# Layer 0 around a selective scan: work moved between TensorE, VectorE and GpSimd, and the normalisation put ahead of z

### What is the reference?

```python
left, right = split(x, 2)
right = silu(bn(conv1x1(right, cv1_w)))
xh, z = split(right @ in_proj_w.T, 2)              # 128 channels each
xh = silu(depthwise3x3(xh, dw_w) + dw_b)           # nine taps
xs = [rows, columns, rows reversed, columns reversed] of xh
delta = softplus(dts(xs) + dt_b)                   # B, C also from xs
h = exp(delta * A) * h + (delta * u) * B           # scan over 4096 tokens
y = sum(h * C) + D * xs                            # 4 directions, 16 states
yc = layernorm(sum of the four y) * ln_g + ln_b
xr = silu(bn((yc * silu(z)) @ out_proj_w @ cv_w))
l = relu(c3(relu(bn(c2(relu(bn(c1(bn(silu(bn(left @ cv2)))))))))))   # c1, c2: 3x3
out = shuffle(silu(bn(concat(l, xr) @ cv3_w))) + x
```

### Which lines change?

A third depthwise tap goes to TensorE. All four groups of c1 run beside the scan, in steps 0 to 3, then c2 in steps 4 to 7 and c3 a step later each. VectorE makes the three adds of the first delta behind chunk 4 of the depthwise convolution. The stores of u get a semaphore for each chunk, and the order of the projections is interleaved so that the first depthwise chunk starts after the first projections. Behind the scan the eight adds come first, then the normalisation of both halves, then z, then the last product by z.

```diff
-DWPE = 2
+DWPE = 3
+        def dw_bank(j):
+            return F_BANK + j if j < 2 else j % 2
 # SyncE: u stored by chunks
-                sp.wait_ge(dw_up, b * NCH + 4)
+                sp.wait_ge(dw_up, b * NCH + 2)
                 store_xh(0)
-                store_xh(1)
...
-                for n in range(DRING - 1):
-                    load_dub(0, n)
+                load_dub(0, 0)
                 sp.wait_ge(lo_up, s0 + 2)
                 stack(2, LO, 0)
+                for n in range(1, DRING - 1):
+                    load_dub(0, n)
+                sp.wait_ge(dw_up, b * NCH + 4)
+                store_xh(1)
+                sp.wait_ge(dw_up, b * NCH + 6)
+                store_xh(2)
                 sp.wait_ge(dw_up, (b + 1) * NCH)
-                store_xh(2)
+                sp.dma_start(U[1], XC[:, 0:CL]).then_inc(u_in[1], 16)
                 store_xh(3)
 # TensorE: order ahead of the scan
-                for g in (0, 1, 2):
-                    right(g)
+                right(0)
+                right(1)
                 in_xh(0)
+                depthwise(0)
+                right(2)
+                in_xh(1)
                 right(3)
-                in_xh(1)
-                depthwise(0)
+                depthwise(1)
+                in_xh(2)
                 left(0)
                 left(1)
...
-                depthwise(3)
-                c1(0)
+                depthwise(5)
                 pe.wait_ge(xb_up, s0 + 1)
                 rows_b(0, XH[:, 0:CL])
...
-                c1(1)
 # TensorE: beside the scan
-                    if st < 2:
-                        ins = conv(P1, w("c1"), 2 + st, F_BANK, taps)
+                    if st < 4:
+                        ins = conv(P1, w("c1"), st, F_BANK, taps)
-                    elif st < 6:
+                    elif st < 8:
 # TensorE: behind the scan (z came first, then each half of the normalisation)
+                centred(0)
+                meaned(0)
+                centred(1)
+                meaned(1)
+                for n in range(NCH):
+                    in_z(n)
 # ScalarE: squares, Ln and Exp of both halves, then
                 nc.scalar.preload_act_table_set(SILU)
+                for n in range(NCH):
+                    g, odd = divmod(n, 2)
+                    act.wait_ge(z_mm, b * NCH + n + 1)
+                    nc.scalar.activation(parity(Z, g, odd), rows(PS[:, n % 4, :]), ACT.Silu).then_inc(z_up, 1)
 # GpSimd
-                small(s0)
-                big(s0)
-                delta(s0)
                 delta_u(XH[:, 0:CL], s0)
 # VectorE
                 for j in range(NCH):
                     depthwise(j)
+                    if j == 4:
...
+                        nc.vector.tensor_tensor(TE, TE, TU, ALU.add).then_inc(small_up, 1)
...
+                        nc.vector.tensor_tensor(TX, TX, TL, ALU.add).then_inc(big_up, 1)
...
+                        nc.vector.tensor_tensor(DL, TX, TE, ALU.add).then_inc(dl_up, 1)
...
-                        if first and n in (0, 4):
-                            dve.wait_ge(xc_out if n else xh_out, (b + 1) * NC * 16)
+                        if first and n < NC:
+                            dve.wait_ge(xh_out[n], (b + 1) * 16)
+                        if first and n == NC:
+                            dve.wait_ge(xc_out, (b + 1) * NC * 16)
```

More of the change, by code:

```diff
@@ L188, in layer0 @@
         xr_mm, xr_up, o_mm, o_up = sem("xr_mm"), sem("xr_up"), sem("o_mm"), sem("o_up")
-        xh_out, xc_out = sem("xh_out"), sem("xc_out")
+        xh_out, xc_out = [sem("xh_out%d" % i) for i in range(NC)], sem("xc_out")
         u_in = [sem("u_in%d" % i) for i in range(2)]
@@ L284, in store_xh @@
                 def store_xh(c):
-                    sp.dma_start(UD[0, :, c * CL:(c + 1) * CL], XH[:, c * CL:(c + 1) * CL]).then_inc(xh_out, 16)
-                sp.wait_ge(dw_up, b * NCH + 4)
+                    sp.dma_start(UD[0, :, c * CL:(c + 1) * CL], XH[:, c * CL:(c + 1) * CL]).then_inc(xh_out[c], 16)
+                sp.wait_ge(dw_up, b * NCH + 2)
                 store_xh(0)
-                store_xh(1)
                 sp.wait_ge(hi_up, s0 + 1)
@@ L295, in image @@
                 sp.wait_ge(du_out, (s0 + 2) * 16)
-                for n in range(DRING - 1):
-                    load_dub(0, n)
+                load_dub(0, 0)
                 sp.wait_ge(lo_up, s0 + 2)
                 stack(2, LO, 0)
+                for n in range(1, DRING - 1):
[4 more added lines that the diff above has]
+                store_xh(2)
                 sp.wait_ge(dw_up, (b + 1) * NCH)
-                store_xh(2)
+                sp.dma_start(U[1], XC[:, 0:CL]).then_inc(u_in[1], 16)
                 store_xh(3)
-                sp.dma_start(U[1], XC[:, 0:CL]).then_inc(u_in[1], 16)
                 for c in range(NC):
@@ L313, in step @@
                             if c == 0 and k < 2:
-                                sp.wait_ge(xc_out if k else xh_out, (b + 1) * NC * 16)
+                                sp.wait_ge(xc_out if k else xh_out[3], (b + 1) * (NC * 16 if k else 16))
                             else:
@@ L462, in depthwise @@
                     pe.wait_ge(xh_up, b * NCH + rows_for(j) + 2)
-                    if j < 2:
-                        pe.wait_ge(r_up, b * NGR + j + 5)
-                    else:
+                    if 2 <= j < 4:
+                        pe.wait_ge(r_up, (b + 1) * NGR + 2)
+                    if j >= 4:
                         pe.wait_ge(dw_acc, (b * NCH + j - 2) * DWV + 1)
                     for t in range(DWV, 9):
-                        ins = nc.tensor.matmul(PS[:, j % 2, :], w("dw_pe", (t - DWV) * P, P), tap(j, t),
+                        ins = nc.tensor.matmul(PS[:, dw_bank(j), :], w("dw_pe", (t - DWV) * P, P), tap(j, t),
                                                start=(t == DWV), stop=(t == 8))
                     ins.then_inc(dw_mm, 1)
[L473 to L476, removed]
                 def beside(st, n, s):
@@ L482, in beside @@
                     pe.wait_ge(lo_up, s + 3)
-                    if st < 2:
-                        ins = conv(P1, w("c1"), 2 + st, F_BANK, taps)
+                    if st < 4:
+                        pe.wait_ge(bn0_up, (b + 1) * NGR)
+                        ins = conv(P1, w("c1"), st, F_BANK, taps)
                         if n == 15:
                             ins.then_inc(c1_mm, 1)
-                    elif st < 6:
+                    elif st < 8:
                         pe.wait_ge(c1_up, (b + 1) * NGR + 2)
-                        ins = conv(P2, w("c2"), st - 2, F_BANK, taps)
+                        ins = conv(P2, w("c2"), st - 4, F_BANK, taps)
                         if n == 15:
@@ L500, in beside_taken @@
                 def beside_taken(st):
[L501 to L506, removed]
+                    if 1 <= st <= 4:
+                        pe.wait_ge(c1_up, b * NGR + st + 2)
+                    if 5 <= st <= 8:
+                        pe.wait_ge(c2_up, b * NGR + st - 2)
+                    if 6 <= st <= 9:
+                        pe.wait_ge(c3_up, b * NGR + st - 3)
                 pe.wait_ge(o_up, b * NCH + 2)
-                for g in (0, 1, 2):
-                    right(g)
+                right(0)
+                right(1)
                 in_xh(0)
+                depthwise(0)
+                right(2)
+                in_xh(1)
                 right(3)
-                in_xh(1)
-                depthwise(0)
+                depthwise(1)
+                in_xh(2)
                 left(0)
                 left(1)
-                in_xh(2)
-                depthwise(1)
+                depthwise(2)
+                in_xh(3)
+                depthwise(3)
                 left(2)
                 left(3)
-                in_xh(3)
-                depthwise(2)
+                depthwise(4)
                 pe.wait_ge(dw_up, b * NCH + 2)
                 halves(WDT[:, 0:P], XH[:, 0:CL]).then_inc(arg_mm, 1)
-                depthwise(3)
-                c1(0)
+                depthwise(5)
                 pe.wait_ge(xb_up, s0 + 1)
                 rows_b(0, XH[:, 0:CL])
-                depthwise(4)
-                depthwise(5)
+                depthwise(6)
+                depthwise(7)
                 pe.wait_ge(bb_up, s0 + 1)
                 rows_c(0, XH[:, 0:CL])
-                depthwise(6)
-                c1(1)
-                depthwise(7)
                 pe.wait_ge(cb_up, s0 + 1)
@@ L541, in _ @@
                 pe.wait_ge(dw_up, (b + 1) * NCH)
-                pe.wait_ge(c1_up, b * NGR + 4)
+                pe.wait_ge(l_up, (b + 1) * NGR + 2)
                 pe.wait_ge(s_in[0], (b * (STEPS // 2) + 1) * 192)
@@ L577, in step @@
                             add_y(n // 4 - 1, k, c, s)
-                        if n == 12 and 3 <= c * NDIR + k < 7:
-                            c3(c * NDIR + k - 3, s)
-                        if n >= 13 and c * NDIR + k < 6:
```

(106 more changed lines are left out.)

### What does the profiler show before the change?

How to read it: one execution, slowest core, us unless ns; L and a number is a source line. 1 busy time by engine, 2 the same in 40 slices (tenths; PEclk the granted TensorE clock), 3 DMA queues, 4 the chain that set the end, 5 groups by cost and what they waited for, 6 DMA issues and landing times. The chain is left out here.

```text
span 6839.2 us, 67622 instructions
## 1 busy us (share of the span) xinstructions
PE 4931.9 (72%) x17668; PEld 1953.4 (29%) x17668; DVE 5242.5 (77%) x4636; ACT 3589.8 (52%) x6117; POOL 4058.0 (59%) x2155
## 2 busy tenths in 40 slices
PE   6666666666656666656666665987779989989987
PEld 2221112221112221112221111434444443344435
DVE  7999987999996999996999996464555652289953
ACT  5665656666656666655666664454551126522252
POOL 5988974988882988982988981220005540057720
PEclk8887878887878887877888877897889999999998
DMA  5777763777773777772777773000000000000006
GB/s 159 180 180 180 180 157 113 182 180 178 180 174 104 183 180 178 182 177 89 188 181 180 181 175 107 1 0 7 0 7 1 0 10 0 0 1 0 0 3 247
DMA packets 218571, 756.93 MB, mean 111 GB/s; under 512 B 32640, under 2 KB 33024, under 8 KB 211072
## 3 DMA queue, kind: packets, MB, share of 16 engines
q1 hardware_dynamic: 217984, 753.19, 42.7%
q10 hardware_dynamic: 256, 0.07, 0.0%
HBM read 633.46 MB, written 67.11 MB: 102 GB/s over the span
## 5 line engine op out<-in xcount | busy, mean ns | idle before, releaser
L931 POOL TENSOR_TENSOR l_R<-l_R 128x1024 f32<-128x1024 f32 x1024 | 2392.5, 2357 | 334.4 <-DMA l_R<-l_du 294.0
L1041 DVE TENSOR_TENSOR_SCAN l_PS<-l_PS,l_HL,l_R 128x1024 f32<-128x1024 f32 x896 | 2107.2, 2352 | 202.0 <-ACT l_PS L747 108.7
L396 PE MATMUL l_PS<-l_S,l_SEL 96*128 96x512 bf16 x2048 | 756.2, 458 | 1380.5 <-ACT l_HL L760 1242.4
L747 ACT ACTIVATE l_PS<-l_PS,l_A 128x512 f32<-128x512 f32 x2048 | 1268.5, 658 | 882.4 <-PE l_PS L396 882.4
L1047 DVE TENSOR_TENSOR l_R<-l_PS,l_R 128x1024 f32<-128x1024 f32 x896 | 1097.4, 1225 | 31.0
L396 PEld LDWEIGHTS l_PS<-l_S,l_SEL 96*128 96x128 bf16 x2048 | 138.1, 103 | 2175.3 <-ACT l_HL L760 1917.5
L426 PE MATMUL l_PS<-l_R,l_W 128*32 128x512 f32 x4096 | 614.1, 727 | 20.0 <-DVE l_R L1047 20.0
L367 PE MATMUL l_PS<-l_R,l_W 128*128 128x512 f32 x1024 | 589.3, 705 | 12.3 <-ACT l_MID L735 9.6
L1734 POOL TENSOR_TENSOR l2f_H<-l2f_PR 128x512 f32<-128x512 f32 x128 | 161.8, 1264 | 713.4 <-DVE l2f_PR L1817 707.8
L2047 POOL TENSOR_TENSOR l3a_H<-l3a_SQ 128x512 f32<-128x512 f32 x128 | 274.7, 2146 | 458.9 <-DVE l3a_SQ L2147 458.9
L760 ACT COPY l_HL<-l_PS 128x1 f32<-128x1 f32 x896 | 144.4, 161 | 463.8 <-DVE l_R L1047 461.9
(11 more groups left out here) (350 smaller groups left out, 8556.0 us busy)
## 6 DMA issues: line engine op xcount, KB each, us to landing
l_R<-l_du SPq DMA_DIRECT2D x1024, 512.0 KB, 6.4
l_du<-l_R SPq DMA_DIRECT2D x64, 512.0 KB, 2.9
l_R<-l_u SPq DMA_DIRECT2D x56, 512.0 KB, 9.6
l3f_XN<-w SPq DMA_DIRECT2D x26, 1024.0 KB, 13.8
l_R<-xT SPq DMA_DIRECT2D x8, 2048.0 KB, 7.8
l_u<-l_R SPq DMA_DIRECT2D x32, 512.0 KB, 4.9
l_S<-l_HI SPq DMA_DIRECT2D x256, 64.0 KB, 2.3
l_S<-l_MID SPq DMA_DIRECT2D x256, 64.0 KB, 5.4
```

Of the source, the lines that this page charges most:

```text
L396: nc.tensor.matmul(PS[:, 2 * (n % 2) + h, :], SEL[0:96, r * P:(r + 1) * P], S[:, k % 2, q, h * CH:(h + 1) * CH], start=True, stop=True).th ...
L747: ins = nc.scalar.activation(bank, bank, ACT.Exp, scale=A[:, k * NG + g:k * NG + g + 1])
L931: nc.gpsimd.tensor_tensor(DBU[n % BRING], DUB[n % DRING], BB[k % 2], ALU.mult).then_inc(dbu_up, 1)
L1041: nc.vector.tensor_tensor_scan(to[:, ::turn], h[:, ::turn], DBU[n % BRING][:, ::turn], HL[:, k * NG + g:k * NG + g + 1], ALU.mult, ALU.add ...
```

### How fast was the old version?

| what | value |
|---|---|
| the profiled execution, its own time and its span | 6841.1 us, 6839.2 us |
| busy over the span: PE, DVE, ACT, POOL | 72%, 77%, 52%, 59% |
| 94 to 322 us, inside the first scan: DVE busy of 228 | 212.01 us |
| 1010 to 1136 us, between two scans: DVE, ACT, POOL busy of 126 | 77.70, 87.25, 21.70 us |
| one square (L873), Ln (L877), Exp (L880), z activation (L868), mean | 597, 675, 630, 597 ns |
| one ScalarE table load | 1283 ns |
| one 128x1024 product on VectorE (L1047), mean | 1225 ns |
| first delta's three adds on GpSimd (L911, L916, L922) | 2.38, 2.81, 2.65 us |

### Did it help?

Faster: a run takes 0.89% less time than it did.

The changed kernel takes 6776.06 us (median of four runs, 6768.82 to 6789.95) where the kernel before takes 6837.36 us beside it: ratio 0.9911, 95% interval 0.9890 to 0.9932, faster by 61 us or 15 us per image. The profiled execution is one of 6769.33 us, with a span of 6767.4 us. Beside the last set of runs one execution of the kernel before took 8618.17 us at a granted clock of 0.543, and it is left out of the times and ratios there.

The account below looks back on a forecast made before the run. Between scans nothing overlaps: about 129 us per image, with VectorE and ScalarE in turn setting the end. Savings of 11 and 12 us, 23 us in each of four images, make 92 us, less 6 us: 6750 us, range 6722 to 6788.

Parts of the forecast that it names:

- Behind the scan: From the first add to the first output projection, 36.8 us would become 26 us, so 11 us saved per image.
- the part of it laid ahead of the scan: The stretch before the first scan would gain 13 us, counted as 12 us per image because other waits hold the scan.
- Ahead of the scan, the chain on VectorE: The 55.3 us depthwise chain would lose 6.3 us of taps and some 5 us of sharing; three adds bring 3.7 us.
- Sharing with GpSimd: VectorE taps running beside GpSimd's adds cost about 8 us in all; some 5 us of that would go.
- Waits for TensorE, 3 us, go: In the stretch ahead of the scan, 3 us of waits for TensorE would go with the convolutions.
- The earlier start: Ahead of the scan, an earlier first depthwise chunk would give 2.5 us.
- From the chain to the scan: Of 13 us gained ahead of the scan, 12 us were counted, as delta and the tables would still hold it.
- the first scan's wait of 7.58 us for stores of u: This wait would shrink, but the last part of delta and the tables would hold the scan nearly as long.
- the 6 us deducted: Taken off the 92 us gain for two more groups of the convolution beside the scan.
- The way to the other side: Convolution and late loads lengthen each of 64 scan steps by 1.7 us, costing 109 us: 6855 us; slower 0.04.

### Why was the prediction right in sum and wrong in half of it?

The main cause of the measured gain is the new order behind the scan: with that alone the kernel took 6795.68 us, 43 us less than before, and with everything but that it took 6838.29 us, the same as before (ratio 0.9997, interval 0.9987 to 1.0006). The whole change measured 6776.06 us and, in a second set of runs, 6787.90 us. The prediction of 6750 us, range 6722 to 6788, had the direction; the gain of 86 us was too large, and the part of it laid ahead of the scan, 12 us per image, did not come.

- **Behind the scan: right.** Forecast was 26 us from the first add to the first output projection, 11 us saved. The trace has 1035.95 - 1009.23 = 26.7 us instead of 36.8. Over the same stretches ScalarE's busy time fell from 23.30 to 19.72 us (21 were said), two table loads of 1.28 us among what went, and its idle time from 13.6 to 7.1 us (5 were said): the second half of the normalisation no longer waits for adds that stand behind the first half's products. With what follows, the stretch to the first residual add became 12.1 us shorter per image, 48 us in four. How much of it is the order of the adds, of z or the table loads was not tried apart.

- **Ahead of the scan, the chain on VectorE: the terms were near, one was wrong.** The tap moved to TensorE took 8 x 0.78 = 6.2 us out. Sharing with GpSimd fell from 45.2 - 48 x 0.78 = 7.8 us to 33.8 - 40 x 0.78 = 2.6 us, 5.2 where 5 was said; the three adds brought 3.7 us in, as said. "Waits for TensorE, 3 us, go" was wrong: three waits came, 1.95 and 1.67 us for the second and third chunk's products and 1.47 us for ScalarE's part of delta. The earlier start was real (2.5 us), but the second chunk's products did not come early enough to match it. The chain became 6 us shorter here, 7 in the mean of four images.

- **From the chain to the scan: the step that failed.** The prediction took an earlier end of VectorE's chain to be an earlier scan, and counted 12 of 13 us; it did not follow ScalarE's queue. The scan's start hangs on ScalarE's last activation, before through the stores of u that wait for it, now through the table load and the exponential behind it. Counted from the first tap that came no earlier: 1135.41 - 1078.32 = 57.1 us before, 1117.95 - 1061.13 = 56.8 us after. The reason is TensorE's order. The last depthwise product waits until VectorE takes up the sixth chunk, that chunk now stands behind the three adds of delta, and the product for C stands behind that depthwise product. ScalarE lost 5.20 us at the copy of C and had all three parts of delta and the activations of four chunks still to do. With the product for C put ahead of the last depthwise product the first scan began 5.4 us behind the chain instead of 10.8, and the kernel took 6757.72 us.

- **The burst of stores: not in the prediction.** It foresaw that the first scan's wait of 7.58 us for stores of u would shrink, and that delta and the tables would then hold the first scan nearly as long. They held it longer, and the stores came back as a wait three units later: the fourth unit stands 7.70 us for its load of delta u. This load goes out behind the burst, in which the second and third store of u now stand; before the change the third stood there too, but the second had left with the first. Moving both ahead took the wait to 5.31 us. Counted from the end of the last activation, the fourth unit began 17.4 us later before the change, 20.8 us after it and 18.1 us with the two stores early. So most of this distance was there before the change. By the order of SyncE's program it belongs to the rest of the burst, which no run took away.

- **The convolution beside the scan: the 6 us deducted were not needed.** From the fourth unit to the last one of an image 898.8 us passed before and 894.2 and 895.9 us in two traces of the changed kernel (means of four images). With the new order behind the scan alone it was 898.7 us; in the four other kernels that move the convolution beside the scan, 896.0 to 897.1 us. Why it is shorter was not tried; the longer wait ahead of the fourth unit may be part of it.

- **The way to the other side**, 1.7 us more in each of 64 steps, did not come: the first step became longer, from about 61.4 to about 67.4 us, which is the wait ahead of the fourth unit again, and the rest of the scan did not. (Its time of 6855 us is off by its own sum: 6750 and 109 are 6859.)

That the time fell into the range is in part luck. Ahead of the scan 7.0 us of the chain and 2.5 us of an earlier start were gained per image, and 3.5 and 5.9 us were lost again behind them: nothing was left, and 48 us of the forecast are missing. About 17 to 24 us came back beside the scan: the 6 us deducted for the convolution were not needed, and the scan behind its fourth unit became 3 to 5 us shorter in each of four images, for which the prediction had no reason.

The sharing with GpSimd is one that the Trainium skill describes: "GPSIMD Engine Reference", section Specifications, says that its SBUF interfaces are shared with VectorE, with contention where a VectorE instruction has two SBUF inputs. The trace agrees: beside GpSimd's product in the changed kernel five taps with two SBUF inputs took 5.53 instead of 3.90 us, and the one in front of them, which reads PSUM, 0.75 us as always.

```profile
1095.40 2.36 POOL L944 TENSOR_TENSOR l_R<-l_R 128x1024 f32<-128x1024 f32 x1 [10.45 <-DVE l_R L1044]
1095.93 5.53 DVE L1027 SCALAR_TENSOR_TENSOR l_R<-l_R,l_W 128x512 f32<-128x512 f32 x5
1102.15 3.90 DVE L1027 SCALAR_TENSOR_TENSOR l_R<-l_R,l_W 128x512 f32<-128x512 f32 x5
```

Taken one by one, only the first of the five ran long: 2.38 us, to 1098.31, 0.55 us past the end of the product; the others took 0.75 us each. In the kernel before, two taps took 2.74 and 2.73 us beside GpSimd instructions of 2.65 and 2.61 us. So the sharing cost one long tap for each of these GpSimd instructions, not a factor on every tap.

### What carries over to other kernels?

When work leaves the engine that is busiest ahead of a start, follow what the start really waits for: here another engine's in-order queue, which stood behind a product of a third engine that waited for the work just moved. A store split by chunks is earlier only if its place in the issuing engine's program is earlier too; behind a later wait it joins the burst it was meant to avoid. Grouping stages by kind, so that an engine goes through them without waiting for its partner to come back, was the part of this change that paid: 43 us with nothing else changed.

### What did the runs show of the hardware that was not expected?

The delay at the copy of C was made longer by TensorE's clock. After 4.34 us of waiting the six matmul records of the last depthwise chunk took 5.40 us, where the chunk before took 2.74 us:

```profile
1088.86 2.74 PE L476 MATMUL l_PS<-l_R,l_W 128*128 128x512 f32 x6
1095.95 5.40 PE L476 MATMUL l_PS<-l_R,l_W 128*128 128x512 f32 x6 [4.34 <-DVE l_R L1027]
```

The granted clock of 1095 to 1102 us was 0.56, near the lower level of 1.2 GHz, and of 1084 to 1091 us it was 1.00, the upper one of 2.4 GHz. That is what the Trainium skill's "TensorE: Matmul & The Clock Gate" describes in its Part 1, where an idle array falls back to the lower level. With the product for C in front of that chunk, the wait of 4.34 us became two, of 1.81 and 0.54 us, the granted clock of 1086 to 1094 us was 1.00, and the chunk took 2.84 us:

```profile
1086.20 1.98 PE L374 MATMUL l_PS<-l_R,l_W 128*128 128x512 f32 x4 [1.81 <-ACT l_R L743]
1088.72 2.84 PE L476 MATMUL l_PS<-l_R,l_W 128*128 128x512 f32 x6 [0.54 <-DVE l_R L1027]
```

So the repair also took away 2.6 us of slow matmuls.
